# Flamingo pair kernel: value and means products per batch on row halves in two banks, maxima rows turned between the transposed scores

**Trace summary.** The page is one execution under the profiler, slowest core; times in us unless marked ns, Lnnn a source line. Parts: engine busy times, 40 slices in busy tenths (PEclk is TensorE's granted clock), DMA queues, the critical chain, the costliest instruction groups (busy, mean ns, idle before and its releaser), DMA issues.

```text
span 46.5 us, 1007 instructions; the slowest of 8 cores (46.0 to 46.5 us)
## 1 busy us (share of the span) xinstructions
PE 42.1 (91%) x376; PEld 27.5 (59%) x376; DVE 30.2 (65%) x67; ACT 28.2 (61%) x64; POOL 25.2 (54%) x34
## 2 busy tenths in 40 slices
PE   3999999499999999999999999999999999999400
PEld 1337435379788423248577567862976669999200
DVE  1603895999969998002937498797877750797900
ACT  0927349988989950353992799998919433354000
POOL 4910904699975000799608999997992000294000
PEclk9999999999999999999999999999999999999999
DMA  0498699889997999899982000000000000000051
GB/s 0 106 245 232 158 324 260 165 174 361 401 289 190 380 321 227 285 389 370 303 297 99 20 0 0 0 0 0 14 14 0 0 0 0 0 14 0 0 186 40
DMA packets 2965, 6.82 MB, mean 147 GB/s; under 512 B 816, under 2 KB 1392, under 8 KB 2704
## 3 DMA queue, kind: packets, MB, share of 16 engines
q1 hardware_dynamic: 2672, 6.36, 46.0%
q10 hardware_dynamic: 288, 0.39, 2.9%
HBM read 6.49 MB, written 0.26 MB: 145 GB/s over the span
## 4 chain that ended last, share of the span: by engine, by line
PE 80%; ACT 4%; POOL 3%; DVE 3%; issue 2%; DVEq 1%; POOLq 1%
PE banks L450 9%; PE banks L583 8%; PE banks L504 8%; PE banks L643 6%; PE banks L564 4%; PE banks L488 4%; PE banks L489 4%; PE banks L467 4%; POOL y L1012 3%; PE banks L691 3%; PE banks L676 3%; PE banks L475 3%; PE banks L652 2%; PE banks L637 2%; PE banks L586 2%; PE banks L609 2%
## 5 line engine op out<-in xcount | busy, mean ns | idle before, releaser
L990 POOL TENSOR_TENSOR w_lo<-w,w_hi 128x512 fp32r<-128x512 f32 x4 | 5.0, 1273 | 0.4 <-DVE wq_s L849 0.4
L450 PE MATMUL banks<-const-bfloat16-1.0 128*128 128x512 bf16 (+1 forms) x12 | 4.4, 523 | 0.8 <-PEq L1081 0.8
L773 DVE TENSOR_REDUCE neg_max<-banks 128x2 f32<-128x1024 f32 x4 | 4.6, 1216 | 0.5 <-PE banks L475 0.5
L983 POOL TENSOR_TENSOR kern_half<-kern 128x512 f32<-128x512 f32 x2 | 2.5, 1276 | 4.4 <-DMA kern<-in_kern 4.4
L995 POOL TENSOR_TENSOR w<-q_f,q_scale 128x512 f32<-128x512 f32 x3 | 3.7, 1268 | 1.8 <-DMA q_scale<-in_q_scale 1.8
L583 PE MATMUL banks<-kern,x1t 128*128 128x256 f32 x16 | 4.5, 392 | 0.0
L1012 POOL TENSOR_TENSOR y<-x,bias_g 128x256 f32<-128x256 f32 x2 | 1.4, 736 | 5.3 <-DVE x L895 5.3
L339 ACT ACTIVATE prob<-banks 128x512 f32<-128x512 f32 (+1 forms) x6 | 4.0, 744 | 0.2
L504 PE MATMUL banks<-prob,v 128*64 128x512 f32 x16 | 3.7, 598 | 0.0
L450 PEld LDWEIGHTS banks<-const-bfloat16-1.0 128*128 128x128 bf16 x12 | 1.6, 139 | 3.1 <-issue 3.0
L789 DVE TENSOR_TENSOR pair_sum<-prob 128x512 f32<-128x512 f32 x4 | 3.1, 813 | 0.4 <-ACT prob L339 0.4
(11 more groups left out here) (145 smaller groups left out, 108.1 us busy)
## 6 DMA issues: line engine op xcount, KB each, us to landing
lora_ab<-in_lora_ab SPq DMA_DIRECT2D x4, 512.0 KB, 9.0
kern<-in_kern SPq DMA_DIRECT2D x1, 1024.0 KB, 12.6
q_scale<-in_q_scale SPq DMA_DIRECT2D x1, 1024.0 KB, 14.8
bias_rows<-in_bias_rows SPq DMA_DIRECT2D x1, 512.0 KB, 15.4
pack_c<-in_pack_c SPq DMA_DIRECT2D x1, 321.0 KB, 15.4
ctx<-in_ctx ACTq DMA_DIRECT2D x1, 256.0 KB, 3.0
x_in<-in_x SPq DMA_DIRECT2D x1, 256.0 KB, 3.7
xt_in<-in_xt SPq DMA_DIRECT2D x1, 256.0 KB, 9.0
```

The costliest lines, as they stand in the source:

```text
L450: mm(bank[b][:, 0:width], idle_stationary, idle_moving[:, 0:width], start=True, stop=True)
L773: v.tensor_reduce(neg_max[:, b, 2 * g:2 * g + 2], pair(b, g)[:], AX.X, ALU.max, negate=True).then_inc(max_done, 1)
L990: g.tensor_tensor(w1_lo[:, k, :], w1[:, k, :], w1_hi[:, k, :].bitcast(F32), ALU.subtract).then_inc(w1_lo_done, 1)
```

**Starting point.**

| what | us |
|---|---|
| time before, median of 2 runs | 48.99 (48.52 to 49.46) |
| the profiled execution: its own time | 48.33 |
| the profiled execution: span of its slowest core | 46.5 (46.0 to 46.5 over the cores) |
| PE busy | 42.1 (91% of the span) |
| PEld (weight loads) | 27.5 (59%) |
| DVE, ACT, POOL busy | 30.2, 28.2, 25.2 |
| PE in the chain that ended last | 80% of the span |

**Computes.**

```python
def _L0_xattn_ref(x, init, Wq, bq, Wk, bk, Wv, bv):
    q = jnp.einsum('dc,bct->btd', Wq, init) + bq
    k = jnp.einsum('dc,bct->bdt', Wk, init) + bk[None, :, None]
    R = jnp.einsum('btd,bds->bts', q, k)
    attention = jax.nn.softmax(R, axis=-1)
    v = jnp.einsum('oc,bct->bto', Wv, x) + bv
    out = jnp.einsum('bts,bsc->bct', attention, v)
    return out

x = x + jnp.tanh(g_xattn[0]) * _L0_xattn_ref(_layernorm(x, axis=-1), ctx_4096, ...)
```

**Modification.** The fixed value weight is no longer block diagonal (128 x 128) but the 64 x 64 weight twice, one above the other (128 x 64). Each value product is split in two, one per batch on its own half of the rows, into bank 2 for batch 0 and bank 3 for batch 1; the product with the means is split alike, into columns 256 to 319 of the same banks. The rows of maxima move: batch 0 into the two halves of bank 0, batch 1 into banks 4 and 6 as before. On TensorE the row (0, 1) is turned before the product with the means, (1, 0) between the transposed scores (0, 0) and (0, 1), and (1, 1) between (0, 2) and (0, 3). On ScalarE u_neg is copied after the values, and the high part of the second query ahead of the second row. On VectorE the last row copy stands ahead of the value bias.

```diff
-B_GATES = B_WV0 + P
+B_GATES = B_WV0 + C
+        v0_pair, u_pair = ps[1][:, :, 0:T // 2], ps[1][:, :, T // 2:T // 2 + C]
-        wv0_t = pack_b[:, B_WV0:B_WV0 + P]
+        wv0_t = pack_b[:, B_WV0:B_WV0 + C]
-        wv0_g = sb("wv0_g", [P, P])
+        wv0_g = sb("wv0_g", [P, C])
+        def row_of_maxima(b, h):
+            return bank[0][0:1, HALF[h]] if b == 0 else bank[4 + 2 * h][0:1, 0:T // 2]
...
                 act.wait_ge(row_ready, 2 * b + h + 1)
-                A(qa[MAX_ROW:MAX_ROW + 1, b, HALF[h]], bank[4 * b + 2 * h][0:1, 0:T // 2], ACT.Copy).then_inc(row_done, 1)
+                A(qa[MAX_ROW:MAX_ROW + 1, b, HALF[h]], row_of_maxima(b, h), ACT.Copy).then_inc(row_done, 1)
...
             shift_row(0, 0)
-            act.wait_ge(u_ready, 1)
-            A(u_neg[:], bank[1][:, 0:P], ACT.Copy, scale=-1.0).then_inc(u_done, 1)
-            shift_row(0, 1)
             act.wait_ge(qa_done, 3)
             A(qb[0:C, 1, :], qa[0:C, 1, :].bitcast(F32), ACT.Copy).then_inc(qb_hi1_done, 1)
+            shift_row(0, 1)
             act.wait_ge(v0_ready, 1)
-            A(v0[:, :, :, 0:C], bank[3].rearrange("p (c b o) -> p c b o", c=KC, b=PB), ACT.Copy).then_inc(v0_done, 1)
+            A(v0[:].rearrange("p c b o -> p b c o"), v0_pair.rearrange("p b (c o) -> p b c o", o=C), ACT.Copy).then_inc(v0_done, 1)
+            act.wait_ge(u_ready, 1)
+            A(u_neg[:].rearrange("p (b o) -> p b o", b=PB), u_pair, ACT.Copy, scale=-1.0).then_inc(u_done, 1)
             shift_row(1, 0)
             exponentials(0, 0, [both])
...
             natural(1, 1)
+            pe.wait_ge(row_done, 1)
+            max_row(0, 1)
             pe.wait_ge(wv0_done, 1)
-            mm(bank[1][:, 0:P], mean_var[0][:, 0:1].broadcast_to([P, P]), wv0_g[:], start=True, stop=True).then_inc(u_ready, 1)
-            max_row(0, 1)
+            for b in range(PB):
+                last = mm(u_pair[:, b, :], mean_var[0][rows(b), 0:1].broadcast_to([C, P]), wv0_g[rows(b), :], start=True, stop=True)
+            last.then_inc(u_ready, 1)
             for c in range(KC):
-                last = mm(bank[3][:, cols(c)], x_in[:, cols(c)], wv0_g[:], start=True, stop=True)
+                for b in range(PB):
+                    last = mm(v0_pair[:, b, cols(c, C)], x_in[rows(b), cols(c)], wv0_g[rows(b), :], start=True, stop=True)
             last.then_inc(v0_ready, 1)
 
-            max_row(1, 0)
             operands(0)
             transposed(0, 0)
+            max_row(1, 0)
+            transposed(0, 1).then_inc(tr_ready, 1)
+            pe.wait_ge(v0_done, 1)
             pe.wait_ge(u_done, 1)
-            transposed(0, 1).then_inc(tr_ready, 1)
+            transposed(0, 2)
             max_row(1, 1)
-            pe.wait_ge(v0_done, 1)
-            transposed(0, 2)
             transposed(0, 3).then_inc(tr_ready, 1)
...
+            dve.wait_ge(row_ready, 4)
+            v.tensor_copy(qa[MAX_ROW:MAX_ROW + 1, 1, HALF[1]], row_of_maxima(1, 1)).then_inc(row_last_done, 1)
             dve.wait_ge(bv0_in, 16)
             dve.wait_ge(u_done, 1)
             v.scalar_tensor_tensor(out=bv0_g[:], in0=bv0_row[:], scalar=tg[:, GX0:GX0 + 1], in1=u_neg[:],
                                    op0=ALU.mult, op1=ALU.add).then_inc(bv0_done, 1)
-            dve.wait_ge(row_ready, 4)
-            v.tensor_copy(qa[MAX_ROW:MAX_ROW + 1, 1, HALF[1]], bank[6][0:1, 0:T // 2]).then_inc(row_last_done, 1)
...
-    fixed = [np.eye(P, dtype=np.float32), diagonal(i["L0_xattn_Wv"].T), on_all(i["g_xattn"]), on_all(i["g_ffn"])]
+    fixed = [np.eye(P, dtype=np.float32), twice(i["L0_xattn_Wv"].T), on_all(i["g_xattn"]), on_all(i["g_ffn"])]
```

More of the change, by code:

```diff
@@ L481, in max_row @@
                 for j in range(2):
-                    last = turn(bank[4 * b + 2 * h][0:1, cols(j)], neg_max[:, b, 2 * h + j:2 * h + j + 1], ident)
+                    last = turn(row_of_maxima(b, h)[:, cols(j)], neg_max[:, b, 2 * h + j:2 * h + j + 1], ident)
                 last.then_inc(row_ready, 1)
```

**Outcome.** The edit cost 1.4% of the run time.

| | before | after |
|---|---|---|
| time, median | 48.97 us (26 runs) | 49.75 us (27 runs) |
| ratio after to before | | 1.0145, 95% interval 1.0103 to 1.0186 |
| span of the slowest core in the profile | 46.5 us | 47.2 us |
| PE busy | 42.1 us, x376 | 42.6 us, x386 |

The kernel became slower by 0.71 us (1.45% of 48.97). Comparisons here use undisturbed executions alone; the plain medians include all of them.

A forecast was written before the change was run, and what follows sets the result against it. The prediction took TensorE to bound 10.3 to 15.8 us, with ScalarE's exponentials just behind. It summed 48.99 + 0.3, less part of the two runs' excess over the profiled 48.33, to 49.1 us, range 48.4 to 49.8.

The forecast's parts named there:

- a small loss: Whole kernel: 49.1 us expected from 48.99; chances 0.07 faster by over 2%, 0.83 within 2%, 0.10 slower by over 2%.
- 0.2 us off the time before: In the sum: part of what the two runs before lie above the profiled execution's 48.33 us was subtracted.
- Halved products gain nothing: Means and value products on TensorE: twenty instructions take 1.1 to 1.5 us, against 1.11 in ten, each behind a weight load.
- 0.15 us for the small instructions: Means and value products on TensorE: twenty small instructions add 0.15 us, judged from eight residual turns at 0.074 each.
- The added copy on ScalarE delays the value products by some 0.3 us: u_neg's 0.28 us copy now precedes the exponentials; they start near 13.3 us and value products some 0.3 us later.
- Under 0.1 us of wait for the last row: On TensorE, the last row, turned one transposed score later, may add under 0.1 us of wait, within the 0.3.
- Little is given back later: After the value products TensorE is nearly gapless to 39 us, so little of the loss is given back.

**Why the prediction was right on the sign and wrong on the way there.**

The forecast was a small loss, 0.3 us and a time of 49.1 us in a range of 48.4 to 49.8. The loss is 0.71 us and the time 49.75 us, 0.05 us inside the range's upper edge. The sign and the range held, the range with some luck; the 0.3 us were less than half of what was measured, and the term that carried them was wrong. The sum also took 0.2 us off the time before, since the profiled execution had been faster than the two runs; no row gave that size, the time before stayed at 48.97 us over 26 runs, and without it the sum would have been 49.3 us.

**The main cause is TensorE's own program order and shape: two separate costs inside the stretch from the first row maximum to the value products.** That interval grew from 7.92 to 8.74 us. Putting the last row of maxima back ahead of the transposed score (0, 2), alone, took 0.38 us off it. Making the products whole again, alone, took 0.33 us off. Both together took 0.72 us off. That left 0.10, which the traces put down to the new place of two other rows of maxima. (Below, the row (b, h) holds the maxima of batch b for half h of its tokens, and the score (b, c) is the transposed score of batch b for quarter c.)

- **Halved products gain nothing.** This held: sixteen small value instructions take 0.89 us, like eight large ones. My reason was half wrong. I read a 128-column load before each instruction as a price that two halves can't share. With the same small instructions on all 128 rows the values took 1.79 us (0.112 each); on row halves they take 0.056 each. So the halves overlap, though each weight load is as long as before (188 ns, against 192 on all rows), but halving the columns saves nothing, as whole rows take 0.112 us for 64 or 128 columns. The overlap only pays back the doubled number of instructions. The Trainium skill, page "TensorEngine Tiling (Array Packing)", section "Key Properties", says that different tiles can load weights and multiply in parallel; the trace agrees, 0.056 against 0.112 us.
- **0.15 us for the small instructions.** As the price of the twenty instructions it came out exactly, 0.37 + 0.89 = 1.26 us against 1.11, though not as I had reasoned: it was read from eight residual turns in 0.59 us, 0.074 each, and here the four of the means take 0.093 each and the sixteen of the values 0.056. As the price of the row halves it was too low. With whole products alone the stage was 0.33 us shorter: the means product holds the chain 0.22 instead of 0.37 us, and the first whole-row instruction behind the values 0.24 instead of 0.43. I had left out the way out of the halves. The same page and section of the Trainium skill say that a change of tiling mode drains TensorE; the trace agrees, with the 0.2 us at the first whole-row instruction. Whether entering the halves costs anything isn't shown: the means product takes 0.37 us on halves, but as four small instructions on all rows it takes 0.39.
- **The added copy on ScalarE delays the value products by some 0.3 us.** This step failed. The exponentials do start later, 5.52 us after the first maximum instead of 4.95 (at 13.36 us, near the 13.3 that I had forecast, by luck), but not because of the copy: with it removed they started at 5.52 us again, since ScalarE then waited 0.28 us for TensorE to turn the row (1, 0), and the scores themselves came no sooner. And their start doesn't set the end: with the last row turned early they started at 5.52 us too, and the value products came 0.38 us sooner. From the first exponential to the first value product it is 3.22 us in the changed kernel, and with both edits 2.80 us were enough. In all these kernels the first value product starts 0.32 us after the start of the last transposed instruction. I took a ScalarE with almost nothing to spare for a ScalarE that binds; it was the exponentials' wait for TensorE (0.23 us at the third one) that showed who led.
- **Under 0.1 us of wait for the last row.** This was mis-sized: 0.38 us. The wait itself is the 0.09 us that I had seen coming. What I left out is the instruction behind the wait: its weights aren't loaded ahead, and the first transposed instruction of batch 1 holds the chain 0.47 us, not 0.23. The maxima of the row (1, 1) were ready early, VectorE idling for 1.60 us until TensorE turned it behind the score (0, 2). Setting the row copy ahead of the bias on VectorE can't win this back, as its input now comes from TensorE 5.80 us after the first maximum, against 4.86 before. The kernel before wasn't free of this wait either: three of its eight cores had it, as the value bias took 1.05 us there.
- **Little is given back later.** This held: the stage lost 0.82 us and the kernel 0.71 (0.50 to 0.91 by the interval of the ratio).

The last 0.10 us, left when the products are whole and the last row is early, are read from traces and not tested by a run. The turn of the row (1, 0), 0.22 us, then stands between the transposed scores instead of ahead of them, and the first of these starts no sooner for it, 3.75 us after the first maximum. So batch 1 begins 0.1 to 0.2 us later than on the five cores of the kernel before that don't wait, and at the same time as on the three that do (6.12 us after the first maximum), but without their slow first instruction. The median over the cores hides this third cost in part. What stays open is why the value bias took longer on those three cores.

**What to carry to other kernels.**

When an engine is nearly gapless, price a wait not only by the idle time but by the first instruction behind it: here 0.09 us of idle cost 0.33. Ask where small row-tile products leave a whole-row stream and return to it: here the return cost 0.2 us, and the tiles only earned back the doubled count of instructions. Look at every core of the kernel before, and not at its slowest alone: three of eight had the wait that the change seemed to bring in. And to find which of two tightly coupled engines leads, look at which one waits for the other late in the stage, not at whose start has moved.

**What the runs showed of the hardware that was not expected.**

With float32 operands on all 128 rows, a matmul instruction with its own weight load took 0.112 us with 64 moving columns and 0.111 with 128. On 64-row halves in two banks, taken in turns, it took 0.056 us, though a single weight load lasted as long (188 ns against 192).

The granted clock fell on some cores of the kernels that have no wait before batch 1, or have it on three cores only, and not in those with the wait on every core. Some cores showed a mean clock of 0.83 to 0.89 in 4 of 4 runs with the last row turned early, in 6 of 11 with both edits, and in 3 of 13 of the kernel before beside them. None did in 4 runs with whole products alone and 4 with small products on whole rows, on the same chip, nor in 32 of the changed kernel. But none did either in 7 runs of the kernel before on another chip. Two cores of one execution with the last row turned early, over the same stretches (busy time of each engine, then the granted clock, the DMA share and GB/s), first core 0:

```profile
18.00:20.00 2.00, 2.00 (x22) 0.71 (x22) 0.89 (x2) 0.72 (x2) 0.94 (x1) 0.98 0.97 351
20.00:22.00 2.00, 2.00 (x28) 1.37 (x20) 0.04 (x1) 1.55 (x4) 1.92 (x3) 0.81 1.00 338
...
24.00:30.00 6.00, 6.00 (x42) 4.21 (x41) 3.73 (x7) 3.51 (x10) 5.31 (x5) 0.81 0.04 17
```

and core 2:

```profile
18.00:20.00 2.00, 2.00 (x22) 0.69 (x22) 0.93 (x2) 0.69 (x2) 0.36 (x1) 1.00 1.02 344
20.00:22.00 2.00, 2.00 (x32) 1.33 (x24) 0.30 (x2) 1.43 (x3) 2.00 (x2) 1.00 0.96 326
```

TensorE is busy without a gap on both from 18 to 22 us, and only core 0 falls, from the 2.4 GHz level to 0.81 of it. It stays there to its end, and the value is no mix of the two levels (1.2 and 2.4 GHz) over time: from 20 to 24 us every stretch of 0.2 us shows 0.81. Its span was 49.2 us against 46.0. So the gap alone doesn't decide it. That the 0.09 us pause protects the clock is no more than a suspicion from these counts, which differ between the two chips as well, and no run was made to test it; it plays no part in the 0.71 us, as the kernel before and the changed kernel were compared at full clock.
